# Shared expert in two halves: the first half's cast weights are stored as bf16 in DRAM and reloaded by SyncE, and x1's ring gets 8 pieces

**Profiler page.** The page is one execution under the profiler, slowest core; times in us unless marked ns, Lnnn a source line. Parts: engine busy times, 40 slices in busy tenths (PEclk is TensorE's granted clock), DMA queues, the critical chain, the costliest instruction groups (busy, mean ns, idle before and its releaser), DMA issues.

```text
span 2574.6 us, 41127 instructions; the slowest of 8 cores (2548.9 to 2574.6 us)
## 1 busy us (share of the span) xinstructions
PE 2434.0 (95%) x15237; PEld 1225.9 (48%) x15237; DVE 789.5 (31%) x991; ACT 1368.4 (53%) x1466; POOL 225.9 (9%) x250
## 2 busy tenths in 40 slices
PE   5799999999999999999999898899999999997799
PEld 3424243343424333342344344677777777763344
DVE  5523323332333233333564110111111111113331
ACT  5699999999999999999742100111111111111110
POOL 1000000010000100003111400010001010002200
PEclk8899999999999999999999999899999999998899
DMA  7491996739995798015238927999999999958841
GB/s 224 92 111 18 165 171 72 76 40 110 108 114 61 83 110 92 1 34 123 82 100 154 213 75 230 310 331 328 322 331 319 328 325 327 325 150 198 186 129 58
DMA packets 90942, 426.58 MB, mean 166 GB/s; under 512 B 7408, under 2 KB 7424, under 8 KB 78592
## 3 DMA queue, kind: packets, MB, share of 16 engines
q0 software_dynamic: 52688, 329.04, 60.5%
q1 hardware_dynamic: 38064, 94.91, 11.1%
HBM read 482.66 MB, written 122.68 MB: 235 GB/s over the span
## 4 chain that ended last, share of the span: by engine, by line
PE 86%; DMA 8%; DVE 2%; issue 2%; ACT 1%; POOL 0%; SPq 0%; DVEq 0%; ACTq 0%; POOLq 0%
PE psS L617 12%; PE psO L628 12%; PE psD L763 9%; PE psGU L746 9%; PE psO L634 8%; PE psGU L739 8%; PE psP L595 6%; PE psD L715 6%; PE psP L600 4%; PE psGU L700 4%; PE psGU L693 3%; DMA gA<-ysd,sloti 3%; PE psX L648 2%; DMA x1a<-x1s 2%; PE psP L558 1%
## 5 line engine op out<-in xcount | busy, mean ns | idle before, releaser
L860 ACT ACTIVATE PT<-psS,consts 128x1024 bf16<-128x1024 f32 x1024 | 1113.0, 1118 | 93.9 <-PE psS L617 84.4
L872 ACT ACTIVATE gs_sb<-psGU 128x512 bf16<-128x512 f32 x226 | 130.1, 576 | 757.8 <-PE psGU L739 425.4
L617 PE MATMUL psS<-QTp,KTp 64*128 64x512 bf16 x2048 | 400.0, 386 | 10.2 <-ACT PT L860 2.4
L628 PE MATMUL psO<-PT,Vp 128*128 128x512 bf16 x1024 | 399.0, 390 | 6.9 <-DVE osb L962 6.0
L634 PE MATMUL psO<-PT,Vp 128*128 128x512 bf16 x1024 | 388.3, 379 | 6.6 <-DVE osb L964 6.6
L746 PE MATMUL psGU<-xsT,wuR 128*128 128x256 bf16 x2024 | 246.3, 274 | 14.3 <-DVE prodR L1024 14.3
L1024 DVE TENSOR_TENSOR prodR<-psGU,gs_sb 128x512 bf16<-128x512 f32 x138 | 89.2, 647 | 553.9 <-PE psGU L746 553.9
L617 PEld LDWEIGHTS psS<-QTp,KTp 64*128 64x128 bf16 x2048 | 101.1, 93 | 320.3 <-issue 279.5
L739 PE MATMUL psGU<-xsT,wgR 128*128 128x256 bf16 x2024 | 245.3, 274 | 6.1 <-DMA wuR<-wub,widx 6.1
L763 PE MATMUL psD<-wdR,prodR 128*128 128x512 bf16 x1012 | 222.1, 379 | 3.0 <-DVE prodR L1024 1.0
L746 PEld LDWEIGHTS psGU<-xsT,wuR 128*128 128x128 bf16 x2024 | 199.2, 98 | 38.9 <-issue 14.6
(11 more groups left out here) (149 smaller groups left out, 1547.8 us busy)
## 6 DMA issues: line engine op xcount, KB each, us to landing
wgb<-wg POOLq DMA_DIRECT2D x8, 2816.0 KB, 42.3
wub<-wu POOLq DMA_DIRECT2D x8, 2816.0 KB, 69.0
wdb<-wd POOLq DMA_DIRECT2D x8, 2816.0 KB, 93.7
wS<-sgu POOLq DMA_DIRECT2D x22, 1024.0 KB
xst<-xf SPq DMA_DIRECT2D x32, 512.0 KB, 7.3
xsd<-zt SPq DMA_DIRECT2D x1, 11776.0 KB, 125.0
xsN<-xsd SPq DMA_DIRECT2D x23, 512.0 KB
ysd<-yb SPq DMA_DIRECT2D x46, 256.0 KB, 14.7
```

The costliest lines, as they stand in the source:

```text
L617: mm = pe.matmul(psS[g % 2][:, h * 512:(h + 1) * 512], KTp[b][rows, kt * 128:(kt + 1) * 128], QTp[b][rows, c * 512:(c + 1) * 512], start=T ...
L628: mm = pe.matmul(psO[:, 0:512], Vp[b][:, kt, 0:128], PT[:, g % NPT, 0:512], start=(kt == 0), stop=(kt == SPC - 1))
L860: act.activation(PT[:, g % NPT, :], psS[g % 2][:], AF.Exp, bias=C_M12, scale=0.125).then_inc(s_exp, 1)
```

**Starting point.**

| what | value |
|---|---|
| median of 3 runs | 2579.54 us (2577.46 to 2671.21) |
| profiled execution, its own time | 2576.22 us |
| its span, slowest core (core 2) | 2574.6 us |
| spans of the 8 cores | 2548.9 to 2574.6 us |
| PE busy | 2434.0 us, 95% |
| DVE / ACT / POOL busy | 31% / 53% / 9% |
| DMA queue of GpSimd (software_dynamic) | 329.04 MB, 60.5% of 16 engines' span |
| DMA queue of SyncE (hardware_dynamic) | 94.91 MB, 11.1% |

**Task.**

```python
x = x + attn(layernorm(x))          # circulant projections, 16 heads, 4 x 4096 tokens, D = 1024
x = x + ffn(layernorm(x))           # no weights in the layernorms
# ffn: E = 8 experts, top 2, F = 1408, and a shared expert of width 2F = 2816
def _swiglu_mlp(x, wg, wu, wd):
    return jax.nn.silu(x @ wg) * (x @ wu) @ wd
y = jnp.einsum('te,etd->td', combine, expert_out)       # routed part, weights times 2.5
return y + _swiglu_mlp(identity, sw_gate, sw_up, sw_down)
```

**Patch.** Each gate-up piece and each down piece of the first half is stored by SyncE, once cast, to a bf16 tensor in DRAM, and GpSimd's reload of a ring buffer waits until that store is done. The stores are issued behind SyncE's wait for all 16 layernorm tiles and behind the first four loads of x1. The second half's pieces are loaded from these tensors by SyncE, in among its output stores; GpSimd's queue there keeps the gathers only. The ring of x1 has eight pieces, of which four lie over buffers that the first two routed blocks write, so ScalarE and VectorE wait for the stores of these. The first gather of routed weights waits for 11 down products instead of 12, and for the stores.

```diff
+    sgub = nc.dram_tensor("sgub", [NFT, 128, 2, NDT, 256], BF16, kind="Internal").ap()
+    swdb = nc.dram_tensor("swdb", [2, 128, NFS, 512], BF16, kind="Internal").ap()
...
-        x1a = at("x1a", [128, 4, 512], F32, S2_AT + 83968)
+        x1aL = at("x1aL", [128, 4, 512], F32, S2_AT + 83968)
+        x1aH = at("x1aH", [128, 4, 512], F32, E_AT + 22528)
+        x1a = [(x1aH if i & 4 else x1aL)[:, i % 4, :] for i in range(8)]
...
+            def load_ws1(q):
+                sp.dma_start(out=wS[1][q % 2][:], in_=sgub[q]).then_inc(s_wS1[q % 2], 16)
...
             for d in range(4):
                 load_x1a(d)
+            for q in range(NFT):
+                sp.wait_ge(s_wS[q % 2], 16 * (q // 2 + 1))
+                sp.dma_start(out=sgub[q], in_=wS[0][q % 2][:]).then_inc(s_wSk[q % 2], 16)
+                if q in (6, 8):
+                    dh = (q - 6) // 2
+                    sp.wait_ge(s_wdS[dh], 16)
+                    sp.dma_start(out=swdb[dh], in_=wdS[0][dh][:]).then_inc(s_wdk[dh], 16)
             sp.wait_ge(s_sc, 512)
             load_xs(0)
             load_xs(1)
+            for d in range(4, 8):
+                load_x1a(d)
             for d in range(16):
                 sp.wait_ge(s_dnE, d + 1)
...
-                if d >= 2 and d + 2 < 16:
-                    sp.wait_ge(s_x1aS[(d + 2) % 4], 16 * ((d + 2) // 4))
-                    load_x1a(d + 2)
+                if d >= 2 and d - 2 < 8:
+                    sp.wait_ge(s_x1aS[(d - 2) % 8], 16)
+                    load_x1a(d + 6)
...
+                if j == NBLK - 2:
+                    for i in range(2):
+                        sp.wait_ge(s_wSk[i], 16 * ((NFT + 1 - i) // 2))
+                        sp.wait_ge(s_wdk[i], 16)
+                    sp.wait_ge(s_gu, 2 * (UB - NPR))
+                    load_ws1(0)
+                    load_ws1(1)
...
+            T = 0
+            for q in range(2, NFT + 1):
+                if q < NFT:
+                    sp.wait_ge(s_gu, 2 * (UB + 4 * (q - 1)))
+                    load_ws1(q)
+                if q in (4, 7):
+                    dh = (q - 4) // 3
+                    sp.dma_start(out=wdS[1][dh][:], in_=swdb[dh]).then_inc(s_wd1[dh], 16)
+                while T < 8 and (T < 2 * q - 13 or q == NFT):
+                    sp.wait_ge(s_cmb, 8 + T + 1)
+                    sp.dma_start(out=outr[T], in_=obuf[:, T % 3, :]).then_inc(s_obS[T % 3], 16)
+                    if T + 3 < 8:
+                        sp.wait_ge(s_obS[T % 3], 16 * (T // 3 + 1))
+                        load_ob(T + 3)
+                    T += 1
...
             for q in range(2, NFT):
                 gp.wait_ge(s_gu, 2 * (UA + 4 * (q - 1)))
-                load_ws(0, q)
+                gp.wait_ge(s_wSk[q % 2], 16 * (q // 2))
+                load_ws(q)
...
                 if j == 0:
                     gp.wait_ge(s_gu, 2 * UR)
-                    gp.wait_ge(s_dn, 12)
+                    for i in range(2):
+                        gp.wait_ge(s_wSk[i], 16 * ((NFT + 1 - i) // 2))
+                        gp.wait_ge(s_wdk[i], 16)
+                    gp.wait_ge(s_dn, 11)
...
-            gp.wait_ge(s_gu, 2 * (UB - NPR))
-            load_ws(1, 0)
-            load_ws(1, 1)
...
             for q in range(2, NFT):
                 gp.wait_ge(s_gu, 2 * (UB + 4 * (q - 1)))
-                load_ws(1, q)
-                if q in (4, 7):
-                    load_wdS(1, (q - 4) // 3)
...
+                    if j == 0 and s == 0:
+                        for r in range(4, 8):
+                            act.wait_ge(s_x1aS[r], 32)
...
+                if i == 0 and j == 1:
+                    for r in range(4, 8):
+                        dve.wait_ge(s_x1aS[r], 32)
```

More of the change, by code:

```diff
@@ L271, in build_program @@
         s_dn, s_dnE, s_ydE = sem("dn"), sem("dnE"), sem("ydE")
-        s_x1aL = [sem(f"x1aL{i}") for i in range(4)]
-        s_x1aS = [sem(f"x1aS{i}") for i in range(4)]
+        s_wS1 = [sem(f"wS1{i}") for i in range(2)]
+        s_wd1 = [sem(f"wd1{i}") for i in range(2)]
+        s_wSk = [sem(f"wSk{i}") for i in range(2)]
+        s_wdk = [sem(f"wdk{i}") for i in range(2)]
+        s_x1aL = [sem(f"x1aL{i}") for i in range(8)]
+        s_x1aS = [sem(f"x1aS{i}") for i in range(8)]
         s_ys = [sem(f"ys{i}") for i in range(2)]
@@ L283, in build_program @@
         N_NORM = 2 * NCH * NPAIR
-        def ws_level(h, q):
-            return 16 * (q // 2 + 1 + h * (6 - q % 2))
         def sync_program(sp):
@@ L322, in load_x1a @@
             def load_x1a(d):
-                sp.dma_start(out=x1a[:, d % 4, :],
-                             in_=x1s[d % 8, :, (d // 8) * 512:(d // 8 + 1) * 512]).then_inc(s_x1aL[d % 4], 16)
+                sp.dma_start(out=x1a[d % 8],
+                             in_=x1s[d % 8, :, (d // 8) * 512:(d // 8 + 1) * 512]).then_inc(s_x1aL[d % 8], 16)
+            def load_ws1(q):
+                sp.dma_start(out=wS[1][q % 2][:], in_=sgub[q]).then_inc(s_wS1[q % 2], 16)
             def load_xs(j):
@@ L338, in sync_program @@
                 sp.dma_start(out=x1s[d % 8, :, (d // 8) * 512:(d // 8 + 1) * 512],
-                             in_=x1a[:, d % 4, :]).then_inc(s_x1aS[d % 4], 16)
-                if d >= 2 and d + 2 < 16:
-                    sp.wait_ge(s_x1aS[(d + 2) % 4], 16 * ((d + 2) // 4))
-                    load_x1a(d + 2)
+                             in_=x1a[d % 8]).then_inc(s_x1aS[d % 8], 16)
+                if d >= 2 and d - 2 < 8:
+                    sp.wait_ge(s_x1aS[(d - 2) % 8], 16)
+                    load_x1a(d + 6)
             for j in range(NBLK):
@@ L356, in sync_program @@
             sp.dma_start(out=acc[:], in_=x1s[8:16].rearrange("t p d -> p t d")).then_inc(s_ac, 16)
-            for i in range(4):
-                sp.wait_ge(s_x1aS[i], 64)
+            for i in range(8):
+                sp.wait_ge(s_x1aS[i], 32)
             def load_ob(T):
@@ L440, in gpsimd_program, with load_ws, load_wdS @@
                     stage(e)
[L442 to L448, removed]
+            def load_ws(q):
+                gp.dma_start(out=wS[0][q % 2][:], in_=sgu[q]).then_inc(s_wS[q % 2], 16)
+            def load_wdS(dh):
+                gp.dma_start(out=wdS[0][dh][:], in_=swd[dh]).then_inc(s_wdS[dh], 16)
             gp.wait_ge(s_proj, NJOB * (NPAIR - 1))
@@ L454, in gpsimd_program @@
             gp.wait_ge(s_pv, SPP * (NPAIR - 1))
-            load_ws(0, 0)
-            load_ws(0, 1)
+            load_ws(0)
+            load_ws(1)
             gp.wait_ge(s_bo, 16)
@@ L478, in gpsimd_program @@
                     gp.wait_ge(s_xn2, 12)
-                    load_wdS(0, 0)
+                    load_wdS(0)
                 if q == 4:
                     gp.wait_ge(s_norm, N_NORM)
-                    load_wdS(0, 1)
+                    load_wdS(1)
                 if q == 5:
@@ L511, in gpsimd_program @@
                 elif j == 1:
-                    for i in range(4):
-                        gp.wait_ge(s_x1aS[i], 64)
+                    for i in range(8):
+                        gp.wait_ge(s_x1aS[i], 32)
                 else:
@@ L688, in shared_unit @@
                 if i % 4 == 0:
-                    pe.wait_ge(s_wS[q % 2], ws_level(h, q))
+                    pe.wait_ge((s_wS1 if h else s_wS)[q % 2], 16 * (q // 2 + 1))
                 if u >= 2:
@@ L712, in shared_down @@
                     pe.wait_ge(s_dnE, 16 * h + d - 1)
-                pe.wait_ge(s_wdS[dh], 16 * (h + 1))
+                pe.wait_ge((s_wd1 if h else s_wdS)[dh], 16)
                 for ft in range(NFS):
@@ L1191, in vector_program @@
             for d in range(16):
-                dve.wait_ge(s_x1aL[d % 4], 16 * (d // 4 + 1))
+                dve.wait_ge(s_x1aL[d % 8], 16 * (d // 8 + 1))
                 dve.wait_ge(s_dn, DA + d + 1)
-                dve.tensor_tensor(x1a[:, d % 4, :], x1a[:, d % 4, :], psD[d % 2][:],
-                                  ALU.add).then_inc(s_dnE, 1)
+                dve.tensor_tensor(x1a[d % 8], x1a[d % 8], psD[d % 2][:], ALU.add).then_inc(s_dnE, 1)
             for j in range(NBLK):
```

**Effect.** The edit cost 0.77% of the run time.

The changed kernel takes 2597.5 us (median of five executions, 2594.42 to 2685.37) beside 2580.32 us before (also of five): a ratio of 1.0077, 95% interval 1.0057 to 1.0096. It is slower by about 17 us by the medians and by about 20 us by the ratio. In some executions of either kernel the cores of one die show a lower granted clock and the time is longer, as in the 2685.37 us here, and the ratios leave these out. The profiled execution took 2597.22 us, its slowest core (core 1) 2595.7 us.

The account below looks back on a forecast made before the run. TensorE was taken to bound the kernel except at a few seams, three of which the change acts on. The terms 38 + 18 - 34 = 22 us gained gave 2558 us, range 2528 to 2590.

Parts of the forecast that it names:

- The three places: Seams where TensorE waits: second shared half (38 us gained), hand-over to the routed blocks (18 us gained), first shared half (34 us lost).
- 34 us of loss in the first shared half: First shared half: 22 us for the stores' bytes on full DMA engines and about 12 us for the late first store.
- 38 + 18 = 56 us of gain elsewhere: Second shared half, gathers landing sooner: 38 us; hand-over to the routed blocks, x1 loads issued before weight gathers: 18 us.
- the term for the stores' bytes: First shared half: 17.3 MB of stores need about 52 us on full DMA engines; counted as 22 us lost after overlap.
- about 10 us of slack: First shared half: the last piece's load, with some 12 MB of stores ahead of it, has only about 10 us to spare.
- the bad case: First half loses some 55 us without overlap, the clock drops in its gaps, the hand-over waits for routed weights: about 2595 us.
- The late first store, 12 us forecast: First shared half: first store waits for all layernorm tiles, moving piece 2's load from about 1339 to 1369 us; about 12 us lost.
- The second half, 38 us forecast: Second shared half: weights on SyncE's queue as bf16 let gathers land sooner; 38 us taken back of at most 43.
- The hand-over to the routed blocks, 18 us forecast: Seam before the routed blocks: with eight pieces the x1 loads are issued before the weight gathers start; 18 us gained.
- the 14.3 us for a routed product: Hand-over to the routed blocks: one of TensorE's two waits at the seam, 14.3 and 6.1 us, behind the 18 us gain.
- The strongest way to the other side: Stores do not overlap, first half loses some 55 us, clock drops in its gaps, hand-over waits for routed weights: about 2595 us.

**Why the prediction was wrong.**

The forecast was 22 us faster (2558 us, 2528 to 2590) and the kernel became about 17 us slower, 2597.5 us (20 us as a mean of the cores). The three places and the sign of each were read rightly, and all three were mis-sized: 34 us of loss in the first shared half were 54.8, and 38 + 18 = 56 us of gain elsewhere were 34.4 (means of the cores). Of the 42 us between forecast and outcome about 21 lie in the first half, 12 at the hand-over and 9 in the second half.

**Main cause of the slowdown: storing 17.3 MB of bf16 weights in the first shared half takes about 51 us of DMA time from engines that were already full, and the casts of the next weights come later by most of it.** With the stores' bytes kept but every wait of a reload for a store taken away, the units of the first half took 233.2 us, against 186.1 us without stores. With the waits kept and an eighth of the bytes, 201.3 us. With both, as in the changed kernel, 240.6 us. With the stores of the two down pieces (5.77 MB) moved to a place where the DMA engines had room, the same units took 221.3 us. GpSimd's queue (casts and scatters) needed 126 us of engine time for its 23.60 MB before and 124 us after, while SyncE's queue took 53.7 us more for 18.35 MB more, so nothing was hidden.

**The failed step: the term for the stores' bytes.** The prediction priced them rightly (about 52 us; about 51 by the rate measured here), and then entered 22 us, because part would overlap the slower casts and not all stores lie ahead of the last reload. Nothing it had read said that full engines have room for overlap: their busy share was 1.00 to 1.01 with casts at 169 GB/s, and the low rate was the price of a cast and not spare capacity. The bytes alone cost 233.2 - 186.1 = 47.1 us. Of these, 44.8 - 5.9 = 38.9 us are TensorE waiting for the weights, close to the 12 MB ahead of the last reload (36 us at 334 GB/s). The remaining 8 us are matmuls at the lower clock: with the bytes alone the slowest core had five long gaps, and the unit behind each took 5.1 to 5.9 us instead of 3.45, 10.4 us together; without stores seven of the eight cores had one such unit (1.7 to 2.9 us more) and the eighth none. The sum took off an overlap that was not there and about 10 us of slack of which nothing showed, and it named the clock only for the bad case.

**The late first store, 12 us forecast.** The first store waits in SyncE's program for all 16 layernorm tiles, and the reload of the third weight piece (piece 2) for the store. The gap was 18.4 us on the slowest core (17 to 19 on all), and the waits with an eighth of the bytes cost 15.2 us. The prediction let that reload go at about 1369 us and its 12 us mean a landing about 10 us later; it went at 1375, since the store itself took 8 us behind four loads of x1, and landed after 10. This mechanism was right. The two costs overlap: 15.2 + 47.1 = 62.3, and together they cost 54.5. With the first two stores issued early the stage shrank by only 11.2 us.

**The second half, 38 us forecast.** The mechanism held: VectorE no longer sits in combines whose gathers are queued behind cast loads, and TensorE's wait for its products fell from 31.3 to 7.0 us in the mean of the cores. The units shrank from 192.0 to 163.5 us, so 28.5 us. The 38 us had been read from the slowest core, whose wait was 35.5 us; core 2, that core, gained 30.3. Part of what is left is VectorE waiting for the output rows of x1 that SyncE loads in the same program as the weights, on the slowest core of the changed kernel (its line in the list of waits, and SyncE's issues at that place):

```profile
DVE obuf L1079 <- DMA obuf<-x1s: 23.5, 5, 8.8
```

```profile
2435.04 0.42 SPq L395 DMA_DIRECT2D wdS<-swdb  x1
2435.55 0.38 SPq L398 DMA_DIRECT2D out<-obuf  x1
2453.47 0.32 SPq L384 DMA_DIRECT2D obuf<-x1s  x1
2453.88 0.38 SPq L331 DMA_DIRECT2D wS<-sgub  x1
```

The next load of a row block waits for the store that frees its buffer, here 18 us; that store was issued right behind the load of a down piece. Before the change VectorE's wait for these rows was 13.1 us on the same core. The prediction took the gathers to be the whole of it. (Its 16.8 MB of cast loads are 17.3, 11 pieces of 1.05 MB and two of 2.88; no term hangs on that.)

**The hand-over to the routed blocks, 18 us forecast.** The x1 loads no longer wait behind weight gathers, on any core. But the 14.3 us for a routed product were read from the slowest core; three of the eight cores (1, 5 and 7) did not have that wait at all, and core 3 had 2.1. Down products and routed blocks together gained 4.7 + 1.2 = 5.9 us in the mean. The three cores without it had been the quickest in that execution. They had nothing to gain here, and they lost more in the first half (54.9 to 63.1 us, against 49.8 to 51.1 on cores 0, 2, 4 and 6; why is open): core 1 went from 2554.3 us to 2595.7 and became the slowest, while core 2 went from 2574.6 to 2575.9. Which cores are quick changes between executions: in the four executions of the changed kernel that the ratio uses, the slowest was core 1, 0, 2 and 0.

**The strongest way to the other side** was named: no overlap, 55 us lost in the first half, 2595 us. The first half did lose 54.8 us and its clock did drop, though the 54.8 are the bytes and the late first store together. The hand-over waited only 4.5 us for routed weights on the slowest core, and the second half gave back less than forecast. The range ended below it, at 2590 us.

That the place of the stores was the fault, and not the reuse of bf16 weights, is shown by the kernel without stores, whose bf16 tensors are cast during the attention instead: the second half's units took 161.8 us, the first half's 186.1, and the kernel was faster than before, 0.9907 (0.9886 to 0.9928).

**What to carry to other kernels.**

Where the busy share of the DMA engines is 1.0 and the next work hangs on a transfer, count a new transfer at its whole DMA time (here 47 us of about 51), also when it comes from another queue, and also when the transfers that fill the engines show a low rate; look for a stretch with a low share (here 0.30 over the first 54 us of the down products before the change) and put it there, or leave it out. A wait that is read from the slowest core has to be looked up on all cores before its removal is counted: the time of the kernel is set by whichever core is last after the change. Count the clock with each gap that a change opens, not only in the bad case.

**What the runs showed of the hardware.**

- Casting DMAs and plain ones did not hide behind each other: 126 and 124 us of engine time for the same 23.60 MB of casts and scatters, and 53.7 us on top for 18.35 MB of other transfers (342 GB/s), although the former moved at 169 to 216 GB/s.
- Three 1 MB cast loads that were issued as soon as their buffer was free landed after 24.6 to 29.6 us with the stores in flight (slowest core), where two in the kernel before had taken 20.0 and 13.3 us; the first reload, early in the stage, took 10.3 us.
- After a gap of 13.11 us in the changed kernel TensorE's next 8 matmuls took 3.57 us instead of 1.89, which is the lower of its two clock levels (1.2 instead of 2.4 GHz); after one of 3.40 us they took 1.89, the time at full clock. Gaps of like length did not always do the same: after 3.25 us, in the kernel with an eighth of the bytes, they took 2.93. Of the 54.8 us of the first half about 8 are not waits: the waits for pieces grew from 6.1 to 53.0 us. The Trainium skill, "TensorE: Matmul & The Clock Gate", section "HAM oscillation — how this bites in real kernels", tells of a kernel that waits for DMAs between its groups of matmuls and starts each group at the lower clock; the group of 3.57 us agrees.
